# Splitting a second layer's projection weights in later rounds of the first layer

## The edit

The raw taps are still scaled in round 3. ACT makes the high parts of pair 0 in round 7 and of pair 1 in round 8, at the start of its round; DVE makes the low parts of pair 0 at the end of round 8 and of pair 1 at the end of round 9. SyncE stores W1 just before the convolution weights of step 4 (it was before those of step 0), and waits for the landing and loads the first half of x before those of step 5.

```diff
--- before.py
+++ after.py
@@ -52,7 +52,10 @@
 AHEAD_STEPS = (4, 5, 7)
 
 HIGH_STEPS = {4: (0,), 5: (1,), 6: (2,), 7: (3,), 8: (4, 5), 9: (6, 7), 10: (8, 9), 12: (10, 11)}
-SPLIT_W1 = 3
+SCALE_TAPS = 3
+HIGH_W1 = (7, 8)
+LOW_W1 = (8, 9)
+STORE_W1 = 4
 RAW_SLOTS = (2, 3, 4, 5, 6, 7, 8, 9)
 STAT_SLOT = 3
 DIRECT_COPIES = {1: (0, 0), 2: (0, 1), 3: (0, 2), 4: (0, 3), 5: (1, 0), 6: (1, 1), 7: (1, 2), 8: (1, 3)}
@@ -534,12 +537,14 @@
                     sp.wait_ge(s_out[h], img * OUTS)
                 sp.dma_start(X[:, :, h * HALF:(h + 1) * HALF], x_v[img, :, :, h * HALF:(h + 1) * HALF]).then_inc(s_x[h], 16)
 
-            for q in range(PAIRS):
-                sp.wait_ge(s_w1f, 2 * KT * (q + 1))
-                sp.dma_start(w1_d[q], W1S[:, q, :, :, :].rearrange("p h k n -> p (h k n)")).then_inc(s_w1s, 16)
-            sp.wait_ge(s_w1s, 16 * PAIRS)
-            residual(0, 0)
             for m in range(STEPS):
+                if m == STORE_W1:
+                    for q in range(PAIRS):
+                        sp.wait_ge(s_w1f, 2 * KT * (q + 1))
+                        sp.dma_start(w1_d[q], W1S[:, q, :, :, :].rearrange("p h k n -> p (h k n)")).then_inc(s_w1s, 16)
+                if m == STORE_W1 + 1:
+                    sp.wait_ge(s_w1s, 16 * PAIRS)
+                    residual(0, 0)
                 sp.wait_ge(s_low, m + 1)
 
                 for e in range(2):
@@ -831,9 +836,9 @@
 
             def normalise(img, c):
 
-                if img == 0 and c == SPLIT_W1:
+                if img == 0 and c in HIGH_W1:
                     act.wait_ge(s_w1c, 1)
-                    for q in range(PAIRS):
+                    for q in (HIGH_W1.index(c),):
                         for k in range(KT):
                             act.activation(spread_half(q, 0, k), spread(q, k), ACT.Copy, scale=WSC[:, 1:2]).then_inc(s_w1h, 1)
                 if 0 <= c - 3 < NC:
@@ -1330,10 +1335,8 @@
                     V.tensor_tensor(QM[:, d % 2, :].rearrange("p (j h d) -> p j h d", j=4, d=D0), qv,
                                     bc(QX[:, d % 2, :, :].rearrange("p j (h o) -> p j h o", o=1), [P, 4, HEADS0, D0]),
                                     ALU.subtract).then_inc(s_qsub, 1)
-                if img == 0 and c == SPLIT_W1:
+                if img == 0 and c == SCALE_TAPS:
                     scale_taps()
-                    for q in range(PAIRS):
-                        split_w1(q)
                 d = c - 4
                 if 0 <= d < NC:
                     dve.wait_ge(s_ket, img * NC + d + 1)
@@ -1357,6 +1360,8 @@
                     V.tensor_tensor(hb, hb, bc(INVA[:, c % 2:c % 2 + 1, :], [P, KT, C]), ALU.mult).then_inc(s_xn, 1)
                 if c == 2 or (3 <= c <= NC and img == 0):
                     low0(img, c - 1)
+                if img == 0 and c in LOW_W1:
+                    split_w1(LOW_W1.index(c))
                 if img == 0 and c == 0:
                     across(1, 4, 2)
                 if img == 0 and c == 2:
```

## What the kernel has to compute

```python
    x = x + _L0_conv_ref(_gn(x), W_qkv, W_out, b_out, g_norm, g_out)   # rmsnorm, linear attention, 4 heads of 32, rmsnorm
    x = x + _L1_conv_ref(_gn(x), w_qkv, w_dw, w_pw, w_proj, ...)       # qkv, 5x5 depthwise and grouped 1x1 conv,
                                                                       # relu linear attention, projection, batch norm
```

## The kernel as it stood

| what | value |
|---|---|
| time, median of 3 runs | 897.11 us (887.82 to 897.81) |
| the profiled execution | 896.32 us; span of the slowest core (1) 894.5 us |
| spans of the cores | 893.6, 894.5, 886.5, 886.4, 882.3, 884.0, 884.5, 877.8 us |
| granted TensorE clock, cores 0 and 1 / others | 0.938, 0.935 / 0.955 to 0.965 |
| busy share PE / DVE / ACT / POOL | 86% / 70% / 53% / 26% |
| the chain that ended last | PE 68%, DVE 16%, ACT 6%, issue 5%, DMA 2% |

### One profiled run, no edit

The page is one execution under the profiler, slowest core; times in us unless marked ns, Lnnn a source line. Parts: engine busy times, 40 slices in busy tenths (PEclk is TensorE's granted clock), DMA queues, the critical chain, the costliest instruction groups (busy, mean ns, idle before and its releaser), DMA issues.

```text
span 894.5 us, 27203 instructions; the slowest of 8 cores (877.8 to 894.5 us)
## 1 busy us (share of the span) xinstructions
PE 766.2 (86%) x11842; PEld 449.1 (50%) x11842; DVE 629.2 (70%) x1053; ACT 473.9 (53%) x738; POOL 229.3 (26%) x315
## 2 busy tenths in 40 slices
PE   0589794999899899999889979579999989999986
PEld 0257541447454645545465664244655564645544
DVE  4899647746787456679847993875678755667854
ACT  0687575554475245335447845666556525533651
POOL 0659956700000110000029713780000021000001
PEclk9988776788999999999999997879999999999999
DMA  8231350022554102477338300002355410245536
GB/s 235 79 131 46 96 157 0 1 68 58 122 138 113 58 1 68 132 193 195 106 86 238 103 2 1 0 1 68 76 119 133 111 49 1 69 109 131 124 96 188
DMA packets 58325, 82.79 MB, mean 93 GB/s; under 512 B 6880, under 2 KB 35424, under 8 KB 57184
## 3 DMA queue, kind: packets, MB, share of 16 engines
q1 hardware_dynamic: 58208, 81.06, 34.6%
HBM read 31.13 MB, written 13.11 MB: 49 GB/s over the span
## 4 chain that ended last, share of the span: by engine, by line
PE 68%; DVE 16%; ACT 6%; issue 5%; DMA 2%; POOL 1%; SPq 1%; POOLq 0%; DVEq 0%; ACTq 0%
PE PS L1696 15%; PE PS L1599 12%; PE PS L1715 4%; PE PS L1784 4%; PE PS L1546 4%; PE PS L1528 3%; PE PS L1623 3%; PE PS L1465 3%; PE PS L1793 3%; PE PS L1680 3%; DVE ST L1059 2%; PE PS L1556 2%; DVE CT L1162 2%; PE PS L1508 1%; PE PS L1433 1%
## 5 line engine op out<-in xcount | busy, mean ns | idle before, releaser
L1696 PE MATMUL PS<-CT,CW 64*32 64x512 f16 x5760 | 178.4, 380 | 10.7 <-issue 10.7
L1162 DVE COPY CT<-CT 32x2176 f16<-32x2176 f16 x192 | 137.9, 718 | 7.5 <-DMA CT<-QKV 1.6
L738 POOL TENSOR_TENSOR QAH_SPLIT<-QA,QAH_SPLIT 128x512 fp32r<-128x512 f32 x16 | 21.0, 1312 | 453.2 <-ACT QAH_SPLIT L965 453.2
L1599 PE MATMUL PS<-XN,W 128*128 128x512 f16 x528 | 121.0, 392 | 3.7 <-DVE QKV L1174 2.5
L1696 PEld LDWEIGHTS PS<-CT,CW 64*32 64x32 f16 x5760 | 78.7, 92 | 89.7 <-issue 31.2
L1174 DVE SCALAR_TENSOR_TENSOR QKV<-PS,QKV 128x512 f16<-128x512 f32 x96 | 65.6, 690 | 56.6 <-ACT QKV L900 33.3
L900 ACT ACTIVATE QKV<-PS 128x512 f16<-128x512 f32 x96 | 57.0, 598 | 59.8 <-PE PS L1599 52.6
L1599 PEld LDWEIGHTS PS<-XN,W 128*128 128x128 f16 x528 | 52.3, 100 | 71.5 <-issue 17.8
L1274 DVE SCALAR_TENSOR_TENSOR X<-PS,VEC,X 128x512 f32<-128x512 f32 x64 | 45.9, 746 | 30.2 <-PE PS L1715 30.2
L1715 PE MATMUL PS<-QAH_SPLIT,PA 128*128 128x512 f32 x192 | 53.0, 420 | 12.3 <-DVE QAH_SPLIT L1142 10.0
L1528 PE MATMUL PS<-DIRECT_SPLIT,PD 128*128 128x512 f32 x192 | 52.0, 413 | 2.3 <-DVE X L1274 2.2
(11 more groups left out here) (187 smaller groups left out, 1441.5 us busy)
## 6 DMA issues: line engine op xcount, KB each, us to landing
CT<-QKV SPq DMA_DIRECT2D x192, 144.5 KB, 2.7
X<-in_x SPq DMA_DIRECT2D x4, 2048.0 KB, 12.4
out_y<-X SPq DMA_DIRECT2D x16, 512.0 KB, 4.7
CW<-wc_split SPq DMA_DIRECT2D x48, 160.0 KB, 3.4
XN<-in_x SPq DMA_DIRECT2D x14, 512.0 KB, 6.1
QA<-OQ SPq DMA_DIRECT2D x32, 128.0 KB, 2.5
WPA<-in_wpa SPq DMA_DIRECT2D x16, 128.0 KB, 3.5
QA<-OK SPq DMA_DIRECT2D x16, 128.0 KB, 2.5
```

What stands on the lines that cost most here:

```text
L1162: V.tensor_copy(CT[to:to + 32, m, :, h, 0:NB * WP], CT[low:low + 32, m, :, h, WP:(NB + 1) * WP]).then_inc(s_cth, 1)
L1599: last = MM_(PS[:, n % 4, :].rearrange("p (c b w) -> p c b w", c=NC // 2, w=W), W1[:, a, k, ty, :], half_rows(b, k, bh, t), start=(i == 0) ...
L1696: last = MM_(PS[32 * g:32 * g + 32, 2 * m + R, :].rearrange("p (b w) -> p b w", w=W), CW[64 * R:64 * R + 64, n % CWR, g % 2, a, dx, :], mv ...
```

## On the chip

The kernel now needs 0.66% more time.

| | before | after |
|---|---|---|
| time, median of 21 runs each | 895.31 us | 899.04 us |
| ratio after / before, 95% interval | | 1.0066 [1.0041, 1.0091] |
| span of the slowest core, profiled execution | 894.5 us (core 1) | 898.0 us (core 6) |
| median span of the 8 cores, profiled execution | 885.3 us | 888.6 us |
| first matmul of the output stage, image 0, median of the 8 cores | 108.2 us | 118.4 us |

The changed kernel is slower by 0.66%, 5.9 us of 895.31 (3.7 to 8.1 us by the interval).

What follows compares the result with a forecast made beforehand. The prediction took a thin chain through DVE, ACT and PE in image 0's first-layer rounds as the bound: -2.4 + 2 us (split), +10 (wait), less about 1 (slack), about +8.5 on 897.1, giving 905.5 us, range 897 to 911.

Steps and rivals of the forecast that it cites:

- the order in the one DMA queue: SyncE's queue, first layer, image 0: store 5 behind the load of x lands near 112 us; output stage near 117 us.
- The rival: SyncE's queue: small stores pass the load of x, rounds 8 and 9 hide most of the split; 895 us, no chance given.
- what the split gives back in rounds 8 and 9: DVE, end of rounds 8 and 9: the split's halves take about 1.4 us each, giving back some 2 of 2.4 us.
- The wait: ACT's conversion 9 waits for store 5 to free its ring slot, delaying the output stage on PE: +10 us.
- The split: DVE's split of the weights moved from round 3 to rounds 8 and 9: -2.4 + 2 us.
- the slack of about 1 us: Around conversion 9 and in the later stages: less about 1 us of the delay.

## Review

### Why the prediction was right, and which terms were off

**The main cause of the slowdown is the order in the one DMA queue, as forecast.** The change puts the 2 MB load of x's first half ahead of the store of convolution step 5. ACT's conversion of step 9 writes the same ring slot and waits for that store: 10.41 us on the slowest core, 8.8 to 10.4 us on the eight cores, against none before. The copies of q stand behind it on ACT, so PE waits 10.1 us and the output stage begins at 118.4 instead of 108.2 us (medians of the cores). The forecast had the load of x leave near 100 us (101.38), the conversion near 112 us (113.84) and the output stage near 117 us (119.41 on this core). The rival, that the queue lets the small stores pass the load, fell: the store's last transfer landed at 113.8 us, 0.8 us behind the load (0.8 to 1.0 us on the eight cores). With the load alone moved behind the stores of steps 5 to 7, the split left late, the output stage began at 111.2 us, and the kernel took 0.9967 [0.9923, 1.0011] of the time before, where the changed one took 1.0066 [1.0041, 1.0091] (another chip, each against the kernel before on its own). With the split put back into round 3, the load ahead of that store alone still made the output stage 5.4 us and the end of the median core 4.5 us (2.4 to 6.7) later.

What a queue in order does was there to be read before the change: a load issued right behind such a load of x took 11.3 us to land, a store alone 1.8 us. The Trainium skill, "DMA: Bandwidth & Descriptors", section "Queues, rings and completion order", says that on each DMA engine the descriptors of an issuer's queue are consumed in ring order; the 10.41 us agree.

**The term that failed: what the split gives back in rounds 8 and 9.** The forecast was 2.4 us won in round 3 and about 1.4 us a pair, some 2 us in all, given back. DVE's start of each round, median of the cores in us:

| round | 3 | 4 | 5 | 6 | 7 | 8 | 9 | 10 |
|---|---|---|---|---|---|---|---|---|
| before | 44.9 | 53.9 | 61.0 | 68.6 | 76.1 | 83.8 | 90.8 | 95.6 |
| after | 44.1 | 50.8 | 58.0 | 64.9 | 73.0 | 80.7 | 90.8 | 98.6 |

Round 3 becomes 2.3 us shorter, as forecast, and the kernel is 3.1 us ahead until round 8 (0.8 us of it were there when round 3 began); rounds 8 and 9 then give back 3.1 and 3.0 us. The step sized the moved work by its duration in the old place, where POOL was idle: 0.43 us an instruction. In the new place POOL works without a gap, and an instruction takes 0.63 us, 1.57 us at most: each ends 0.23 to 0.24 us behind the POOL instruction that ran when it began, on all cores, and the longest stand beside POOL instructions of 1.5 us. Taken alone, with the load of x out of the way, the late split starts the output stage 2.8 us later than the split in round 3 (111.2 against 108.4 us); it doesn't win there, it costs. In the time this isn't to be seen (0.9967 and 0.9950 of the kernel before, with intervals that overlap); the median core ends at 886.4 and 884.6 us, 1.8 us later (0.1 to 3.9).

The Trainium skill, "SBUF — State Buffer", section "SBUF: two separate sides", says that a VectorE instruction with two SBUF inputs and a GpSimd instruction that reads SBUF lock each other out of a shared port pair for a whole instruction. The split has two such inputs, and the ends 0.23 to 0.24 us behind POOL's agree. No run here took POOL's work away in rounds 8 and 9, so the cause of the longer instructions is read from this match, not isolated.

**The sum.** +8.5 us were forecast, and two terms were off in opposite directions. The wait, put at +10 us, was worth 7.2 us at the output stage (118.4 against 111.2 us with the load moved), as ACT still waits 1.0 to 2.7 us for that store when the load is out of the way. The split, put at -0.4 us net, was worth +2.8 us. That the output stage came out near the forecast is in part luck. The time came to 899.04 us against 905.5 forecast; of these 6.5 us, 1.8 us lie in the time of the kernel before, 897.1 us from three runs and 895.3 us from 21.

Of the +10.2 us at the output stage, +5.9 us (3.7 to 8.1) are there in the time. So some 4 us came back later, more than the slack of about 1 us that the forecast gave. In the profiled executions the lag of the changed kernel, median of the cores, is 10.2 us at the output stage of image 0, 9.6 us at the first matmuls of L1546 in the second layer, 8.0 us at their next group, 3.9 us at the output stage of image 1, and 4.1 us at the last group of L1546. A new overlap of transfers doesn't show: the second half of x was loaded 6.7 us later on the slowest cores (124.13 against 117.48 us), and nothing waited for it. Nor is a plain wait of ACT seen to come back: with ACT held for 5.1 us in the kernel before, the output stage began 4.8 us and the median core ended 4.9 us later (3.1 to 6.0 over the runs).

One thing hides part of a loss in the time, which is that of the slowest core. In the kernel before, two neighbouring cores often have a lower granted clock, and one of them sets the time. In the profile before these are cores 0 and 1: core 1 had 0.81 in each 5 us from 55 to 100 us, and again from 115 to 140 and from 165 to 210 us, so it was held at neither of the two levels, 0.50 (1.2 GHz) and 1.00 (2.4 GHz). Core 2 had 1.00 in these stretches, and core 6 of the profile after isn't such a core either. Cores 1, 2 and, after, 6 (stretch, busy times, then the granted clock as a share of 2.4 GHz, DMA share, GB/s):

```profile
55.00:100.00 45.00, 41.04 (x584) 31.74 (x585) 42.13 (x67) 35.52 (x59) 38.66 (x53) 0.81 0.32 92
```
```profile
55.00:100.00 45.00, 36.01 (x600) 27.67 (x600) 43.75 (x69) 35.61 (x59) 41.20 (x52) 1.00 0.31 91
```
```profile
55.00:100.00 45.00, 35.66 (x563) 27.89 (x561) 44.27 (x67) 32.72 (x54) 41.20 (x51) 0.96 0.16 43
```

PE on core 1 was busy 41.04 of the 45 us, on core 2 36.01. They began the output stage at 107.6 and 107.4 us, but core 1 reached L1546 at 198.9 us and core 2 at 187.3 us. A pair of neighbours both below 0.945 over the whole run was there, on one chip, in 16 of 20 runs of the kernel before, in 0 of 7 with the late split and the load of x moved, in 2 of 7 with the split back in round 3 and the load before step 5, in 4 of 8 with the split in round 3 and the load before step 8, and in 4 of 10 of the kernel before with ACT held for 5 us; for the changed kernel, on another chip, in 1 of 19. The slowest core ends 11.1 us behind the median one in the kernel before (895.6 and 884.6 us), 5.9 us in the changed one (896.8 and 890.9 us, the other chip). So every kernel that was changed here has fewer such pairs, the late split the fewest, which would hide part of its cost and of the wait. With so few runs, and the changed kernel on another chip, this is a hint; why it is so, no run here isolates. What else gives back the 4 us stays open.

### What to carry to other kernels

In a queue that works in order, ask of each transfer that you move which later, small transfers now stand behind it and who waits for those: here a load at 101.38 us whose data were first used at 130.08 us held up 80 KB stores on which a ring slot, ACT and PE hung. Put the small ones with waiting consumers first. And price moved work by what the other engines do in its new place, POOL above all for DVE, not by its duration in the old one.

### What the runs showed of the hardware

The same DVE instruction on 128x192 elements took 0.42 to 0.44 us with POOL idle and 0.62 to 1.57 us with POOL busy, when it ended 0.23 to 0.24 us behind the POOL instruction beside it (64 instructions of each). Stores of 80 KB issued 0.45 us and later behind a 2 MB load in one queue landed up to 9.9 us after their issue, about when the load did, against 1.8 us alone. Holding ACT with 54 copies of one element a partition took 5.13 us, 0.095 us each, although the trace shows 0.19 us for each: they overlap, and 54 times 0.19 us would have been the 10 us that were meant. A granted clock of 0.81, beside 0.50 and 1.00, held on two neighbouring cores while the two others of their die had 1.00 (55 to 100 us). It was not always the same pair, and it cost some 10 us by 200 us into the kernel (198.9 and 199.3 us at L1546 against 187.3 to 191.2 us on the other cores), more than the whole effect of this change on the time.
